# A transformer with expert layers on eight cores: choice of two experts in parts, weights turned once, last search spread out, results turned in their own layer

## The chip, the cores and the metric

The kernel runs as one program on all 8 cores of one Trainium2 chip. Cores 0 to 3 (one die) compute the first batch row, cores 4 to 7 the second. The metric is the device time of the slowest core, in microseconds (us).

## The reference

Four layers, each with half a feed-forward part, an attention, and the feed-forward part again, all as residuals on x [2, 1024, 128], every part on a layer norm of x:

```
x = x + 0.5 * ffn_l(norm(x)); x = x + attn_l(norm(x)); x = x + 0.5 * ffn_l(norm(x))      for l = 0..3
ffn_0: relu(x W1 + b1) W2 + b2, hidden 512
ffn_1: p = softmax(x Wr) over 8 experts; the two largest, divided by their sum, are the weights;
       y = sum_e weight_e * (silu(x Wg_e) * (x Wu_e)) Wd_e, hidden 512
ffn_2: the same with hidden 256, and the weights are softmax(p1, p2) of the two largest probabilities
ffn_3: each expert takes the T*2/8 = 256 tokens of its row with the largest p;
       y[token] += p * gelu(x W1_e) W2_e, hidden 512
attn_0: retention; attn_1: softmax in a window of 128 with slopes; attn_2: gated linear; attn_3: random features
```

All products count in float32. Each is computed as three TensorE products of parts (high*high + low*high + high*low), a part being a float32 rounded to fp32r and what is left over.

## The kernel before

**Stages.** The work is a row of stages, each one block of five instruction streams (TensorE, VectorE, ScalarE, POOL and SyncE, which issues the DMAs) ending in a barrier: load, ffn, retention, ffn, moe1, window attention, moe1, moe2, gated attention, moe2, moe3, feature attention, moe3. In the moe parts every core computes all 1024 tokens of its row; in the last, `own_choice_stage` (L1251), only its own 256. Ahead of each stage stands a norm stage: `norm_stage` (L154), where x doesn't yet hold the result of the stage before, or `normalise_stage` (L304). At some stage starts the semaphores are cleared first, which all engines wait for.

**Norm stage.** The result of the stage before lies in `yT` (y_features), features by tokens, in SBUF. TensorE turns it with eight 128x128 transposes into PSUM (`nc_t`, L387), or after an attention multiplies it with the output weights (L191). VectorE adds it to x, two tiles at a time (L216), and makes the statistics; ScalarE and POOL normalise; TensorE turns xn; `keep_busy` (L110) gives TensorE products of the identity that nothing reads.

**Gated stages** (`gated_experts_stage`, L1000; two of moe1 with NC = 4, two of moe2 with NC = 2). The loop runs over chunks k: 8 experts x 2 groups of 512 tokens x NC pieces of 128 hidden features, so 64 or 32 chunks. Per chunk: TensorE `ups(k)`, 6 matmuls of 128x512 for gate and up into one of three PSUM slots, three chunks ahead of `down(k)`, 3 matmuls. Between them ScalarE `silu` (L1141), VectorE `full` (L1161), ScalarE `hidden_high` (L1148), VectorE `hidden_low` (L1165). After NC chunks a step is done: VectorE multiplies with the token's weight for this expert (`scaled`, L1181), POOL adds it to yT (L1231). The first steps' results (2 in moe1, 4 in moe2) are stashed by ScalarE, since their weights aren't there yet, and weighed later (L1172). The last add to yT is VectorE's (L1219).

**Weights of the products.** They arrive by DMA in raw form. ScalarE rounds the high parts (`round_weights`, L1126), POOL subtracts for the low parts (`low_of_weights`, L1226), for three experts ahead (RING = 3). `round_weights` runs after chunk k's own work in ScalarE's order; `rounded_at` (L1052) says from which chunk an expert is rounded. `ups` of a new expert waits for `w_split`.

**Router** (`router_programs`, L469). TensorE makes the logits, VectorE the probabilities (Exp on ScalarE at L544), then `first_choice`, `second_choice` and `weights` on VectorE, small steps on 128x64 and 128x8, each waiting for the one before through a semaphore (`Chain`). In mode "softmax" (moe2) ScalarE takes an Exp of the difference (L548). These parts stand by hand between the first chunks' `make_full` and `make_low`: first choice, full 0, full 1, low 0, second choice, full 2, low 1, full 3, low 2, weights. At chunk TURN_AT = 5 TensorE turns the weights, eight transposes, into the PSUM slot of chunk 8; VectorE copies them in two halves (L704, `take_turned`), and `ups(8)` waits for both. SyncE stores them to memory (L523) and loads each expert's row of weights back, spread over the partitions (L1067).

**moe3** (`choice_experts_stage`, L743). As above with Gelu and no gate, and 6 matmuls a chunk. Which tokens an expert takes is found by a search of 8 rounds over the probabilities' bits, 16 trial values each; then the ties are ordered, and the weights turned and copied (L623).

**The last stage** (L1251). 16 half experts k, 256 hidden features each on the core's own 256 tokens. In step k = 0 to 7 stands round k of the search: VectorE counts above the trials (`open_round`, L562, all 1024 tokens), TensorE sums over partitions (`sum_round`, L570, ahead of `ups(k + 2)`), VectorE keeps (`close_round`, L576). Steps 8 and 9 take the least value and the sides, order the equal ones (L596 to L600) and make the weights (`take_weights`, L607 to L1464). Results wait in a stash, are turned (L387) and weighed into x (L1475), from step 10 on; the output goes at L1310.

## Time and profile before

| | us |
|---|---|
| median of 3 runs | 1371.03 |
| lowest and highest run | 1370.83, 1389.34 |
| profiled execution, its own time | 1364.25 |
| its span (core 7, the slowest) | 1362.4 |
| spans of cores 0 to 6 | 1355.8, 1350.3, 1355.3, 1353.5, 1350.4, 1359.2, 1356.4 |
| mean granted clock of TensorE, core 7 (others 0.938 to 0.945) | 0.934 |

The rows further down are of core 7. The profiled execution is one of its own, beside the three timed ones. The stages that the text speaks of stand in its span at: first moe1 130.5 to 274.8, second moe1 398.4 to 544.8, first moe2 552.7 to 634.4, second moe2 887.8 to 972.3, moe3 981.9 to 1096.0, the last 1300.0 to 1362.4, each norm stage in the 8 us before the stage that follows it.

### The profile page before, as it was taken

How to read it: one execution, taken by the hardware profiler on the slowest of the kernel's cores; microseconds unless marked ns; L12 is line 12 of the kernel's file. 1: busy time of each engine (PE TensorE's matmuls, PEld its weight loads, DVE VectorE, ACT ScalarE, POOL GpSimd, SP SyncE). 2: the span in 40 equal slices, each digit the busy share in tenths (PEclk: the TensorE clock that was granted, in tenths of full speed). 3: DMA queues.
4: the chain of work that ended last, by engine and by line, in shares of the span. 5: the costliest groups of instructions: out<-in, count | busy, mean ns of one | idle time of the engine just before them, and what ended most of it. 6: DMA issues, size and time to landing. Idle time of an engine off the chain costs nothing. (4 is left out here: it accounts for less than half of the span.)

```text
span 1362.4 us, 21085 instructions; the slowest of 8 cores (1350.3 to 1362.4 us)
## 1 busy us (share of the span) xinstructions
PE 1184.3 (87%) x7557; PEld 963.8 (71%) x7557; DVE 906.5 (67%) x1837; ACT 700.7 (51%) x1365; POOL 438.7 (32%) x413
## 2 busy tenths in 40 slices
PE   7799899978888999897389999689889969999877
PEld 6467688745566887676377777677668658888766
DVE  3455788778967887687454545568785964554476
ACT  3205666569985664764332222266578743434264
POOL 0111354103223541363343443127466630000062
PEclk9789999997999999999599999789899989999968
DMA  2102610030036000331100000033213020000030
GB/s 57 51 2 73 212 43 1 1 93 2 2 99 205 1 1 1 94 124 48 56 1 1 1 1 1 16 85 118 64 69 125 1 99 1 1 2 1 1 124 5
DMA packets 34760, 64.13 MB, mean 47 GB/s; under 512 B 5816, under 2 KB 16568, under 8 KB 34400
## 3 DMA queue, kind: packets, MB, share of 16 engines
q1 hardware_dynamic: 34656, 62.78, 14.7%
q8 instruction: 60, 0.98, 0.3%
q14 instruction: 44, 0.36, 0.1%
HBM read 62.48 MB, written 0.29 MB: 46 GB/s over the span
## 5 line engine op out<-in xcount | busy, mean ns | idle before, releaser
L1533 PE MATMUL banks<-moe_a_xn_high,moe_a_w_up_high 128*128 128x512 f32 x256 | 102.0, 398 | 7.3 <-DVE moe_a_combT L704 4.3
L1534 PE MATMUL banks<-moe_a_xn_low,moe_a_w_up_high 128*128 128x512 f32 x256 | 101.3, 396 | 0.0
L1535 PE MATMUL banks<-moe_a_xn_high,moe_a_w_up_low 128*128 128x512 f32 x256 | 101.2, 395 | 0.0
L1141 ACT ACTIVATE moe_b_silu<-banks 128x512 f32<-128x512 f32 x96 | 57.5, 599 | 75.2 <-PE banks L1535 74.7
L1141 ACT ACTIVATE moe_a_silu<-banks 128x512 f32<-128x512 f32 x96 | 57.5, 599 | 71.0 <-PE banks L1535 70.6
L1161 DVE TENSOR_TENSOR moe_b_full<-moe_b_silu,banks 128x512 f32<-128x512 f32 x96 | 65.8, 686 | 39.4 <-ACT moe_b_silu L1141 36.5
L1161 DVE TENSOR_TENSOR moe_a_full<-moe_a_silu,banks 128x512 f32<-128x512 f32 x96 | 65.6, 685 | 35.8 <-ACT moe_a_silu L1141 33.1
L1165 DVE TENSOR_TENSOR moe_a_hidden_low<-moe_a_full,moe_a_hidden_high 128x512 fp32r<-128x512 f32 x96 | 85.8, 894 | 0.4 <-ACT moe_a_hidden_high L1148 0.2
L1165 DVE TENSOR_TENSOR moe_b_hidden_low<-moe_b_full,moe_b_hidden_high 128x512 fp32r<-128x512 f32 x96 | 85.7, 893 | 0.2 <-ACT moe_b_hidden_high L1148 0.2
L1533 PE MATMUL banks<-moe_b_xn_high,moe_b_w_up_high 128*128 128x512 f32 x192 | 77.4, 403 | 6.6 <-DVE moe_b_combT L704 4.3
L113 PE MATMUL banks<-ident 128*128 128x128 f32 x388 | 64.7, 315 | 17.8 <-PEq L83 11.1
L1534 PE MATMUL banks<-moe_b_xn_low,moe_b_w_up_high 128*128 128x512 f32 x192 | 77.1, 401 | 0.0
L1533 PE MATMUL banks<-moe_a_hidden_high,moe_a_w_down_high 128*128 128x512 f32 x160 | 66.0, 412 | 12.6 <-DVE moe_a_hidden_low L912 4.8
L1535 PE MATMUL banks<-moe_b_xn_high,moe_b_w_up_low 128*128 128x512 f32 x192 | 76.8, 400 | 0.0
L113 PEld LDWEIGHTS banks<-ident 128*128 128x128 f32 x388 | 58.1, 226 | 20.2 <-issue 14.5
L2126 ACT ACTIVATE window_chunks_expd<-window_chunks_biased,window_chunks_low 128x256 f32<-128x256 f32 (+1 forms) x128 | 63.4, 537 | 0.3 <-DVE window_chunks_low L2072 0.2
L1535 PE MATMUL banks<-moe_a_hidden_high,moe_a_w_down_low 128*128 128x512 f32 x160 | 63.0, 394 | 0.0
L1534 PE MATMUL banks<-moe_a_hidden_low,moe_a_w_down_high 128*128 128x512 f32 x160 | 62.9, 393 | 0.0
L1148 ACT CAST moe_a_hidden_high<-moe_a_full 128x512 fp32r<-128x512 f32 x96 | 58.9, 613 | 7.2 <-DVE moe_a_full L1161 7.2
L1533 PEld LDWEIGHTS banks<-moe_a_xn_high,moe_a_w_up_high 128*128 128x128 f32 x256 | 48.9, 191 | 19.3 <-POOL moe_a_w_up_low L1226 5.1
L1148 ACT CAST moe_b_hidden_high<-moe_b_full 128x512 fp32r<-128x512 f32 x96 | 58.8, 613 | 6.6 <-DVE moe_b_full L1161 6.6
L1533 PE MATMUL banks<-moe_b_hidden_high,moe_b_w_down_high 128*128 128x512 f32 (+1 forms) x128 | 50.3, 393 | 12.0 <-DVE moe_b_hidden_low L1447 5.6
(555 smaller groups left out, 3338.5 us busy)
## 6 DMA issues: line engine op xcount, KB each, us to landing
moe_a_weight<-weights_by_expert SPq DMA_DIRECT2D x24, 512.0 KB, 10.0
moe_b_weight<-weights_by_expert SPq DMA_DIRECT2D x16, 512.0 KB, 10.1
moe_a_raw_up<-in_moe_up SPq DMA_DIRECT2D x2, 1024.0 KB, 11.6
moe_a_raw_down<-in_moe_down SPq DMA_DIRECT2D x2, 1024.0 KB, 13.7
window_slope<-in_win_slope SPq DMA_DIRECT2D x1, 2048.0 KB, 9.9
moe_b_raw_up<-in_moe_up SPq DMA_DIRECT2D x2, 1024.0 KB, 10.4
moe_b_raw_down<-in_moe_down SPq DMA_DIRECT2D x2, 1024.0 KB, 12.5
moe_a_raw_up<-in_moe_up SPq DMA_DIRECT2D x3, 512.0 KB, 7.0
```

What stands on the lines that cost most here:

```text
L113: pe.matmul(chip.psum[:, 7, 3 * P:4 * P], chip.ident[:, :], chip.ident[:, :], start=True, stop=True)
L1141: act.activation(silu[:, k % 2, :], up_slot(k, 0), ACT.Silu).then_inc(silu_done, 1)
L1148: act.copy(hidden[0][:, (k - 1) % HB, :], full[:, (k - 1) % 2, :]).then_inc(high_done, 1)
L1161: dve.tensor_tensor(full[:, k % 2, :], silu[:, k % 2, :], up_slot(k, 1), ALU.mult).then_inc(full_done, 1)
L1165: dve.tensor_tensor(hidden[1][:, k % HB, :], full[:, k % 2, :], hidden[0][:, k % HB, :].bitcast(F32), ALU.subtract).then_inc(low_done, 1)
L1533: pe.matmul(out, w_high, x_high, start=first, stop=False)
L1534: pe.matmul(out, w_high, x_low, start=False, stop=False)
L1535: return pe.matmul(out, w_low, x_high, start=False, stop=last)
L2126: act.activation(expd[r % 2][:, h, blocks_of(first), :], biased[r % 2][:, h, blocks_of(first), :], ACT.Exp, bias=low[:, r % 2, h:h + 1], s ...
```

## The change

- The choice of two experts is cut into six parts (mark first, take first, mark second, take second, shares, weights), which stand one by one between the `full` and `low` of chunks 0 to 5. In moe2 the softmax of two probabilities comes from a Silu in place of an Exp, with some steps on VectorE, and is asked of ScalarE at k = 4 in place of k = 2.
- The weights are written as 128 x (8 experts x 8 tiles), so that one transpose of 128x64 replaces eight. In the gated stages it stands at chunk 6, ScalarE copies it after chunk 8's `hidden_high`, and `ups(9)` waits for the copy before its second half. In moe3 VectorE makes one copy in place of two.
- POOL makes the high parts itself for the first experts, two in moe2 and one in moe1, by a copy that rounds.
- In all five moe stages before the last, TensorE turns the result within the stage (`turn_result`): plain products with the identity, the last two parts added up in PSUM. Four calls stand before the last down product, twelve and two of `keep_busy` behind it. VectorE's last add and one of POOL's go. The next norm stage has six calls of `keep_busy` in place of eight transposes and four.
- In the last stage the eight rounds stand in steps 0, 1, 3, 4, 6, 7, 9, 10, `sum_round` behind `ups(k + 2)`, ties in steps 11 and 12, weighing from step 13 on. VectorE takes over one copy of rows, and ScalarE rounds the third expert's weights after step 1's work.

The diff, cut to its core (of the choice's routines only the new lines; `choice_experts_stage` gets the same turning as `gated_experts_stage`):

```diff
...
+def tokens_of_result(chip, t):
+    return chip.psum[:, t // 2, t % 2 * P:(t % 2 + 1) * P]
...
+    for t in range(4 * group, 4 * group + 4):
+        features = part[:, (t - 4 * group) * P:(t - 4 * group + 1) * P]
+        mm = pe.matmul(tokens_of_result(chip, t), features, chip.ident[:, :], start=first and t % 2 == 0, stop=not first,
+                       skip_group_check=True)
+    return mm
...
-            if scale is not None:
+            if attended:
...
-            if not attended:
-                keep_busy(pe, chip, 4)
+            else:
+                keep_busy(pe, chip, 6)
...
                 if scale is not None:
-                    dve.wait_ge(y_turned, q + 1)
+                    if attended:
+                        dve.wait_ge(y_turned, q + 1)
...
+    combT = st.sb("combT", [E * TILES, P])
+    by_expert = st.sb("by_expert", [P, E, TILES])
+    turned_weights = chip.psum[0:E * TILES, turned_at, 0:P]
...
     def on_sync(sp):
-        sp.wait_ge(comb_copied, 4 if mode == "choice" else 2)
-        sp.dma_start(chip.weights_by_expert, combT[:, :]).then_inc(stored, 16)
+        sp.wait_ge(comb_copied, 3 if mode == "choice" else 1)
+        sp.dma_start(chip.weights_by_expert.rearrange("e (j p) -> (e j) p", p=P), combT[:, :]).then_inc(stored, 16)
         sp.wait_ge(stored, 16)
...
     def on_tensor_turn(pe):
         pe.wait_ge(comb_ready, 1)
+        if mode != "choice":
+            nc_t(pe, turned_weights, by_expert[:, :, :].rearrange("p e t -> p (e t)"), chip).then_inc(comb_turned, 1)
+            return
...
-        act.activation(part[:, :], part[:, :], ACT.Exp).then_inc(exp_done, 1)
+        act.activation(share[:, :], part[:, :], ACT.Silu).then_inc(exp_done, 1)
...
         pe.wait_ge(chosen_steps, 3)
-        for t in range(TILES):
-            turn = nc_t(pe, chip.psum[0:E, turned_at + t // 4, t % 4 * P:(t % 4 + 1) * P], chosen[:, t, :], chip)
-            if t % 4 == 3:
-                turn.then_inc(comb_turned, 1)
+        nc_t(pe, turned_weights, by_expert[:, :, :].rearrange("p e t -> p (e t)"), chip).then_inc(comb_turned, 1)
     def copy_chosen(dve):
-        for h in range(2):
-            dve.wait_ge(comb_turned, 3 + h)
-            dve.tensor_copy(combT[:, h * GROUP:(h + 1) * GROUP], chip.psum[0:E, turned_at + h, :]).then_inc(comb_copied, 1)
-    CHOSEN = 4 + (7 if mode == "sum" else 6)
+        dve.wait_ge(comb_turned, 3)
+        dve.tensor_copy(combT[:, :], turned_weights).then_inc(comb_copied, 1)
...
+    def mark_best(dve, value):
+        chosen.done(dve.tensor_reduce(value[:, :], prob[:, :, :], AX_X, ALU.max))
+        chosen.done(dve.tensor_tensor(rank[:, :, :], prob[:, :, :], each(value), ALU.is_ge))
+        chosen.done(dve.tensor_tensor(rank[:, :, :], rank[:, :, :],
+                                      descending[:, :].unsqueeze(1).to_broadcast([P, TILES, E]), ALU.mult))
+    def take_marked(dve, selected):
+        chosen.done(dve.tensor_reduce(part[:, :], rank[:, :, :], AX_X, ALU.max))
+        chosen.done(dve.tensor_tensor(selected[:, :, :], rank[:, :, :], each(part), ALU.is_ge))
+    def mark_first(dve):
+        mark_best(dve, best)
+    def take_first(dve):
+        take_marked(dve, first)
         if mode == "sum":
+            chosen.done(dve.tensor_copy(pick[:, :, :], prob[:, :, :]))
+        chosen.done(dve.scalar_tensor_tensor(prob[:, :, :], first[:, :, :], -2.0, prob[:, :, :], ALU.mult, ALU.add))
+    def mark_second(dve):
+        mark_best(dve, best2)
+    def take_second(dve):
+        take_marked(dve, second)
         if mode == "softmax":
+            dve.scalar_tensor_tensor(part[:, :], best[:, :], 1.0, best2[:, :], ALU.add, ALU.subtract).then_inc(shifted, 1)
+    def shares_of_two(dve):
         if mode == "sum":
+            chosen.done(dve.tensor_tensor(share[:, :], best[:, :], best2[:, :], ALU.add))
+            chosen.done(dve.reciprocal(share[:, :], share[:, :]))
+            chosen.done(dve.tensor_tensor(first[:, :, :], first[:, :, :], second[:, :, :], ALU.add))
         else:
             dve.wait_ge(exp_done, 2)
+            chosen.done(dve.reciprocal(share[:, :], share[:, :]))
+            chosen.done(dve.tensor_tensor(part[:, :], part[:, :], share[:, :], ALU.mult))
+            chosen.done(dve.tensor_scalar(part[:, :], part[:, :], math.e, 1.0 - math.e, ALU.mult, ALU.add))
+            chosen.done(dve.reciprocal(part[:, :], part[:, :]))
+            chosen.done(dve.tensor_scalar(share[:, :], part[:, :], -1.0, 1.0, ALU.mult, ALU.add))
+    def weights_of_two(dve):
+        by_tile = by_expert[:, :, :].rearrange("p e t -> p t e")
+        if mode == "sum":
+            chosen.done(dve.tensor_tensor(pick[:, :, :], pick[:, :, :], each(share), ALU.mult))
+            dve.tensor_tensor(by_tile, pick[:, :, :], first[:, :, :], ALU.mult).then_inc(comb_ready, 1)
+        else:
+            chosen.done(dve.tensor_tensor(first[:, :, :], first[:, :, :], each(part), ALU.mult))
+            chosen.done(dve.tensor_tensor(second[:, :, :], second[:, :, :], each(share), ALU.mult))
+            dve.tensor_tensor(by_tile, first[:, :, :], second[:, :, :], ALU.add).then_inc(comb_ready, 1)
+    def take_turned(act):
+        act.wait_ge(comb_turned, 1)
+        act.copy(combT[:, :], turned_weights).then_inc(comb_copied, 1)
     on_vector = (probabilities, repeat_trials, take_rows) if mode == "choice" else (
...
-                add(2 * n, n % GROUPS, stash[:, n, :])
+                add(min(2 * n, STEPS - STASHED + n - 2), n % GROUPS, stash[:, n, :])
...
-                if n < STEPS - STASHED - 1:
+                if n < STEPS - STASHED - 2:
...
-    TURN_AT = 5
+    TURN_AT = 6
+    BY_POOL = 2 if NC == 2 else 1
...
-            return 0 if e == 0 else 3 * e - 2 if e < RING else (e - RING + 1) * EXPERT + 3
+            return 3 * e - (5 if NC == 2 else 2) if e < RING else (e - RING + 1) * EXPERT + 3
...
-                if k == TURN_AT + SLOTS_UP:
-                    pe.wait_ge(comb_copied, 2)
                 for u in range(2):
+                    if k == TURN_AT + SLOTS_UP and u == 1:
+                        pe.wait_ge(comb_copied, 1)
...
+                if k == CHUNKS - 1:
+                    pe.wait_ge(full_done, CHUNKS)
+                    pe.wait_ge(added, STEPS - 2)
+                    turn_result(pe, chip, chip.yT[:, tokens(0)], 0, first=True)
                 down(k)
+            pe.wait_ge(added, STEPS - 1)
+            turn_result(pe, chip, chip.yT[:, tokens(1)], 1, first=True)
+            pe.wait_ge(scaled_done, STEPS - stashed - 1)
+            turn_result(pe, chip, scaled[:, (STEPS - 2 - stashed) % 2, :], 0, first=False)
+            keep_busy(pe, chip, 2, bank=5)
+            pe.wait_ge(scaled_done, STEPS - stashed)
+            turn_result(pe, chip, scaled[:, (STEPS - 1 - stashed) % 2, :], 1, first=False)
...
-                for e in range(E):
+                for e in range(BY_POOL, E):
...
-                if k == 2 and mode == "softmax":
+                if k == 4 and mode == "softmax":
...
+                if k == TURN_AT + 2:
+                    route_scalar[2](act)
...
             probabilities(dve, meanwhile=lambda dve: split_x(1))
-            first_choice(dve)
+            mark_first(dve)
             make_full(0)
+            take_first(dve)
             make_full(1)
             make_low(0)
-            second_choice(dve)
+            mark_second(dve)
             make_full(2)
             make_low(1)
+            take_second(dve)
             make_full(3)
             make_low(2)
-            weights(dve)
             for k in range(4, CHUNKS + 1):
                 if k < CHUNKS:
                     make_full(k)
                 make_low(k - 1)
-                if k == TURN_AT + 2:
-                    take_turned(dve)
+                if k == 4:
+                    shares_of_two(dve)
+                if k == 5:
+                    weights_of_two(dve)
...
-            y = chip.yT[:, tokens((STEPS - 1) % GROUPS)]
-            dve.wait_ge(scaled_done, STEPS - stashed)
-            dve.wait_ge(added, STEPS)
-            dve.tensor_tensor(y, y, scaled[:, (STEPS - 1 - stashed) % 2, :], ALU.add)
...
-                    pool.wait_ge(w_high, n + 1 + (0 if e == 0 else 3 * e - 2))
+                    if e < BY_POOL:
+                        if n == 0:
+                            wait_matrices(pool, chip, e, all_in)
+                        pool.tensor_copy(high, raw).then_inc(high_by_pool, 1)
+                        pool.wait_ge(high_by_pool, n + 1 + e)
+                    else:
+                        pool.wait_ge(w_high, n + 1 + 3 * (e - BY_POOL))
                     pool.tensor_tensor(low, raw, high.bitcast(F32), ALU.subtract).then_inc(w_split, 1)
...
-                n = step - stashed
+                n = step - stashed if step < STEPS - 2 else -1
...
-        SEARCHED = ROUNDS
+        ORDERED = 3 * ROUNDS // 2 - 1
...
             for k in range(STEPS):
-                if k < SEARCHED:
-                    sum_round(pe, k)
                 if k + 2 < STEPS:
                     ups(k + 2)
+                if k % 3 < 2 and k // 3 * 2 + k % 3 < ROUNDS:
+                    sum_round(pe, k // 3 * 2 + k % 3)
+                if k == ORDERED:
+                    turn_least(pe)
+                if k == ORDERED + 1:
+                    order_equals(pe)
                 down_product(k)
-                if k == SEARCHED:
-                    turn_least(pe)
-                if k == SEARCHED + 1:
-                    order_equals(pe)
...
-            take_rows(act, 0)
-            high_of_weights(2)
             for k in range(STEPS):
                 activate(k)
                 e = k // HALVES
+                if k == 1:
+                    high_of_weights(2)
                 if k % HALVES == 1 and e >= 1:
...
+            take_rows(dve, 0)
...
                 low_of_hidden(k)
-                if k < SEARCHED:
-                    close_round(dve, k)
-                    if k < SEARCHED - 1:
-                        open_round(dve, k + 1)
-                elif k == SEARCHED:
+                if k % 3 < 2 and k // 3 * 2 + k % 3 < ROUNDS:
+                    i = k // 3 * 2 + k % 3
+                    close_round(dve, i)
+                    if i < ROUNDS - 1:
+                        open_round(dve, i + 1)
+                elif k == ORDERED:
                     take_sides(dve)
-                elif k == SEARCHED + 1:
+                elif k == ORDERED + 1:
                     take_weights()
-                elif k in (SEARCHED + 2, SEARCHED + 3, SEARCHED + 6):
-                    e = {SEARCHED + 2: 0, SEARCHED + 3: 2, SEARCHED + 6: 4}[k]
+                elif k > ORDERED + 1:
+                    e = (k - ORDERED - 2) * 2
                     weigh(e)
                     weigh(e + 1)
...
```

## Rows read from the trace of the kernel before

**Rows 1.** the page, part 1: busy time, share of the span, instructions
```profile
PE 1184.3 (87%) x7557; PEld 963.8 (71%) x7557; DVE 906.5 (67%) x1837; ACT 700.7 (51%) x1365; POOL 438.7 (32%) x413
```

**Rows 2.** the windows, slowest core: us, busy (x) PE PEld DVE ACT POOL, PEclk, DMA
```profile
130.50:151.00 20.50, 17.07 (x77) 12.69 (x77) 18.51 (x37) 15.39 (x27) 9.37 (x8) 1.00 0.92 280
160.00:270.00 110.00, 110.00 (x487) 91.09 (x486) 88.75 (x123) 67.78 (x125) 41.39 (x29) 1.00 0.11 39
276.20:284.50 8.30, 8.00 (x54) 7.68 (x54) 5.14 (x29) 4.96 (x12) 1.79 (x4) 0.79 0.71 173
902.20:905.60 3.40, 3.40 (x9) 2.65 (x8) 2.69 (x7) 2.34 (x5) 1.03 (x1) 0.50 0.00 0
```

**Rows 3.** the page, part 5: line engine op, shapes, count, busy, idle before, releaser
```profile
L1533 PE MATMUL banks<-moe_a_xn_high,moe_a_w_up_high 128*128 128x512 f32 x256 | 102.0, 398 | 7.3 <-DVE moe_a_combT L704 4.3
...
L1533 PE MATMUL banks<-moe_b_xn_high,moe_b_w_up_high 128*128 128x512 f32 x192 | 77.4, 403 | 6.6 <-DVE moe_b_combT L704 4.3
```

**Rows 4.** timeline, first moe1 stage: start, length, engine, line, op, [idle before]
```profile
151.70 1.03 PE L387 MATMUL banks<-ident,moe_a_comb 128*8 128x128 f32 x8
...
153.85 1.27 DVE L704 COPY moe_a_combT<-banks 8x512 f32<-8x512 f32 x2
...
155.26 0.47 PE L1533 MATMUL banks<-moe_a_xn_high,moe_a_w_up_high 128*128 128x512 f32 x1 [2.53 <-DVE moe_a_combT L704]
```

**Rows 5.** timeline, start of the first moe1 stage
```profile
134.79 0.23 DVE L658 TENSOR_TENSOR moe_a_rank<-moe_a_prob,moe_a_best 128x64 f32<-128x64 f32 x1
...
138.25 1.29 POOL L1226 TENSOR_TENSOR moe_a_w_up_low<-moe_a_raw_up,moe_a_w_up_high 128x512 fp32r<-128x512 f32 x1 [0.73 <-ACT moe_a_w_up_high L1126]
...
138.54 1.09 DVE L658 TENSOR_TENSOR moe_a_rank<-moe_a_prob,moe_a_best 128x64 f32<-128x64 f32 x1
...
142.52 0.50 PE L1533 MATMUL banks<-moe_a_hidden_high,moe_a_w_down_high 128*128 128x512 f32 x1 [1.70 <-DVE moe_a_hidden_low L1165]
```

**Rows 6.** timeline, first moe2 stage: its start and the first use of a weight
```profile
558.06 0.74 POOL L1226 TENSOR_TENSOR moe_a_w_down_low<-moe_a_raw_down,moe_a_w_down_high 128x256 fp32r<-128x256 f32 x1 [4.36 <-ACT moe_a_w_down_high L1126]
...
560.27 1.28 ACT L548 ACT_TABLE_LOAD   x1
...
562.90 1.28 ACT L1141 ACT_TABLE_LOAD   x1
...
563.94 0.53 PE L1533 MATMUL banks<-moe_a_xn_high,moe_a_w_up_high 128*128 128x512 f32 x1 [2.69 <-POOL moe_a_w_up_low L1226]
...
590.30 1.23 DVE L1172 TENSOR_TENSOR moe_a_stash<-moe_a_stash,moe_a_weight 128x512 f32<-128x512 f32 x1
```

**Rows 7.** timeline: a plain product after attention; end of moe1, start of the next stage
```profile
103.33 2.02 PE L191 MATMUL banks<-w_out,y_features 128*128 128x128 f32 x16 [0.57 <-PEq L83]
...
273.38 0.69 DVE L1181 TENSOR_TENSOR moe_a_scaled<-banks,moe_a_weight 128x512 f32<-128x512 f32 x1 [1.11 <-issue]
...
274.11 0.69 DVE L1219 TENSOR_TENSOR y_features<-y_features,moe_a_scaled 128x512 f32<-128x512 f32 x1
...
276.27 1.06 PE L387 MATMUL banks<-ident,y_features 128*128 128x128 f32 x8 [2.98 <-PEq L78]
...
276.71 0.42 DVE L216 SCALAR_TENSOR_TENSOR x_residual<-banks,x_residual 128x256 f32<-128x256 f32 x1 [1.91 <-PE banks L387]
```

**Rows 8.** groups by line, VectorE, last stage
```profile
L562 DVE TENSOR_SCALAR_CACHE_REDUCE moe_b_above_all<-moe_b_all_rows,moe_b_trial 128x1024 f32<-128x1024 f32 x8 | 10.2, 1279 | 0.3
```

**Rows 9.** timeline, last stage
```profile
1312.08 4.15 POOL L1321 TENSOR_SCALAR moe_b_x_picked<-x_residual,moe_b_own_share 128x256 f32<-128x256 f32 x4
...
1335.64 0.21 DVE L576 TENSOR_SCALAR moe_b_keep<-banks,moe_b_place 128x1 int32<-128x1 f32 x1
...
1343.67 0.22 DVE L607 SCALAR_TENSOR_TENSOR moe_b_chosen<-banks,moe_b_equal 128x64 f32<-128x64 f32 x1 [3.02 <-PE banks L600]
...
1347.92 0.55 PE L1533 MATMUL banks<-moe_b_hidden_high,moe_b_w_down_high 128*128 128x256 f32 x1 [3.36 <-DVE moe_b_hidden_low L1447]
...
1360.21 0.38 SPq L1310 DMA_DIRECT2D out_x<-moe_b_x_own  x1
```

89 lines of the change are left out of this document (30 added, 59 removed).

## Prediction

> **What bounds the kernel now.** I read the page's first lines, then the stages as windows, then each stall in the order of time. TensorE is busy 1184.3 of 1362.4 us [rows 1], and in the body of a gated stage it never stops: 110.00 busy in 110.00 us, 487 matmuls, so 0.226 each at full clock [rows 2]. There the other engines have room (VectorE 88.75 of 110), and removing their work buys nothing. The change can only win where TensorE waits or runs at the lower of its two clock levels: at the start of a gated stage, at the turn of the weights, between stages, and in the last stage. The profiled execution took 1364.25 us, 1.9 more than its span; the median of the three runs is 1371.03. The sum is made against 1364.25 and carried over as a share.
>
> **1. One transpose of the weights, copied by ScalarE.** Before, TensorE does eight transposes (1.03 us) and then stands 2.53 us until VectorE has ended two copies of 8x512 (1.27 for both), 151.70 to 155.26 [rows 4]. Over two stages of each name the page adds the idle that this copy released up to 4.3 + 4.3 us [rows 3], and four times 1.03 for the transposes makes 4.1: 12.7 us. After, one transpose costs 1.03/8 = 0.13, and its copy (64x128) stands on ScalarE behind a rounding, while TensorE has the next down product and the first half of the next up product (3 + 3 matmuls, 1.4 us) before it asks for it. Bounds: nothing waits (gain 12.2); the copy stands behind one 0.6 us activation and one 0.6 rounding and TensorE waits 0.6 in each stage (gain 9.8). ScalarE has spare time here, so I take 0.3 to 0.4 us a stage for transpose and wait: **-11.1**. The store to memory goes out one chunk (2.0 us) later and so do the loads of the weights. The first use in moe2 comes at 590.30 [rows 6]; the old copy ended at 576.5 there, and store and load (10.1 us from issue to landing) took some 12 of the 13.8, so the later store uses the slack up to about nothing; the first weights may come a little late for VectorE, but TensorE goes on from stashed results. In moe1, with twice the chunks per expert, it is far off. In the second moe1 stage this stop is followed by a stretch at the lower clock of nine matmuls, like the one of the last row of [rows 2]: granted 0.50, nine in 3.40 us and the rest of the ninth, some 0.2 each too much, 1.8 lost. It may stay (0) or go (-1.8): **-1.3**.
>
> **2. The choice in parts (both moe1 stages).** VectorE is busy 18.51 of 20.50 us here [rows 2]; the router's small steps (0.2 to 0.3 us) come in lumps between the products' `full` and `hidden_low`, and TensorE waits 1.70 us for `hidden_low` [rows 5], with four smaller waits around it of 0.3 to 1.2: about 5 us late in all by the fifth down product. After, the same steps are in six parts, the last after chunk 5. VectorE's total is unchanged, so what was late by total stays late; only the lumps are smoothed and two parts leave the crowded stretch. Bounds per stage: 0, and 5.0. Two parts of some three to five steps of 0.25 are about 1.5 us, and I take that: **-3.0** for two stages.
>
> **3. The start of moe2 (two stages).** TensorE waits 2.69 us at 563.94 for POOL's low part, and POOL had waited for ScalarE, which had two table loads of 1.28 us (L548, L1141) in front of its roundings [rows 6]. The change takes both table loads out (Silu for Exp, so the table stays) and lets POOL round experts 0 and 1 itself. POOL's queue is then four pairs of copy and low. A low of 128x256 is 0.74 [rows 6]; a copy is not in the trace, the nearest being a POOL multiply of 128x256, 4.15/4 = 1.04 [rows 9]; below it, as with one input instead of two, half of the low, 0.4. From 553.7 on, four pairs are done between 558.3 and 560.9, and TensorE wants the second expert at about 560.7: the wait goes, mostly. What is late next is VectorE. While POOL reads, a VectorE step with two inputs in SBUF stands: L658 took 1.09 us against 0.23 at 134.79, begun 0.3 after a POOL low and ended 0.1 after it [rows 5]. More POOL work in these 8 us, with the choice there too, gives VectorE 2 to 3.5 us of such stands. So of the 2.86 gap and of the 1.8 us that nine matmuls at half clock cost after it [rows 2], I count 1.5 per stage, bounds +2 (POOL's copies at 1.04 and each held) and -4.5: **-3.0**.
> The Trainium skill says the same of the shared ports ("SBUF — State Buffer", SBUF: two separate sides): the pair is locked for a whole instruction, and a VectorE op with two SBUF inputs waits out a GpSimd op that reads SBUF. The row above agrees, and by that rule alone this part would be worth about nothing.
>
> **4. Results turned in their layer (five stages).** Before, after the last down product: scaling 0.69, then an add 0.69, end at 274.80; the next stage begins 1.4 us later, where it clears semaphores, with eight transposes, 1.06, the first add to x at +0.49 [rows 7]. After, 16 calls of plain matmul against the identity do the turn and the last two adds in PSUM. One call is two passes: 2.02/16 x 2 = 0.25 by the row, 0.23 between starts [rows 7]. Four calls come before the last down product (it waited 0.2 for `hidden_low` anyhow, so +0.5), then 4 + 4 + 2 (keeping busy) + 4 = 14 calls, 3.1 us, where 1.38 + latency stood, 1.5: the stage ends 1.1 to 1.9 later, five stages **+8.3**. In return the next stage's first add needs no transpose, -0.1 to -0.6 (sum -1.8), and TensorE, at the lower clock there (0.79 [rows 2]), has less in front of the first transposes of xn, some -0.4 in four stages (-1.7): net **+4.8**. Bounds: +3 if the calls hide in the wait for scaling, +8.3 if the next stage gives nothing back.
> The skill's "TensorE: Matmul & The Clock Gate" (Terms) puts transposing at four times faster for FP32. By it a plain call would be four transposes of 0.13, 0.52, and 14 calls 7.3 us in place of 3.1, this part 20 us dearer. Here 0.13 stands against 0.25 [rows 7]: two, not four.
>
> **5. moe3 with the choice.** One transpose for eight and one copy for two: the old eight took 1.03 between products, as in [rows 4]: **-0.8** (bounds -0.5 and -1.5, as VectorE gets 0.6 back).
>
> **6. The last stage.** Eight rounds of the search, 1.28 us on VectorE each for the comparison [rows 8] and 2.04 with the rest, stand one per half expert. The last closes at 1335.64, the weights begin at 1343.67, TensorE waits 3.36 us at 1347.92, and seven half experts remain. The output goes at 1360.2 [rows 9]. After, rounds stand in two of three steps, so three more half experts are done in the search's time. A group of three costs VectorE two rounds of 2.04 plus three lows of 0.7 to 0.8 and some 1.2 of stands for POOL's lows: 7.6. Four groups less the last free step, with a start 0.9 earlier (one copy less in front), end at 1338 to 1340 against 1335.6. Then least, sides, order (2.1) and weights (3.4) as before: 1346; five steps remain instead of seven to nine, the last output near 1353: **-7.0**. Bounds: -10 (groups at 6.8), -3 (each later group held by POOL like the round that took 4.7 us between closings).
>
> Sum: -11.1 - 1.3 - 3.0 - 3.0 + 4.8 - 0.8 - 7.0 = **-21.4 us**; 1364.25 to 1342.9, -1.57%. On 1371.03: **1349.5 us**. That is inside the 2% (27.4 us) which is about what a measurement of this kernel can tell from no change.
>
> **Rivals.** (a) *The starts come free*: VectorE's stands don't grow, parts 2 and 3 give 3 to 4.5 us in each of four stages, 14 instead of 6, the last stage 9: -31, **1340**. For it: both table loads and the lumps really go. Against: VectorE has no idle time there at all. (b) *The ends and POOL eat the gain*: part 4 at +8.3, parts 2 and 3 together at 0, the last stage -5: -10, **1361**. For it: VectorE's 1.09 us row; and a search that takes eleven steps can be held more often. (c) *The clock*: slower than before. If, after the new short stops at the starts and the tail's thin stretch of small calls, TensorE runs at its lower level for longer, each matmul of 512 columns costs 0.2 us more [rows 2]. It decides from 107 more such matmuls (21.4/0.2), 22 in each of five stages, 9 us of each at half clock; with 35 in each it is -21.4 + 35, 1377.9, and **1385** on the median. For it: nine such matmuls follow a stop of 2.69 us. Against: the stops become fewer, and the first moe1 stage took 1.70 at a granted 1.00. (d) *It does not do what it says*: the one copy comes late on ScalarE and TensorE loses 1.5 a stage on the turn: -16.8, **1354**; within the forecast's own range.
>
> **Chances.** Forecast with (d), -16 to -27: 0.53. (a), over 27: 0.24. (b), -16 to 0: 0.17. (c): 0.06, two thirds of it beyond 2%. Faster by over 2% is (a): 0.24; slower by over 2%: 0.04; within: 0.72. The range 1338 to 1361 (-33 to -10) leaves out (c), a third of (b) and a quarter of (a): 0.18.
>
> **What would show it.** In a gated stage: one L387 transpose, a ScalarE copy of combT, no PE wait over 0.5 us on it. In moe2: no table load after L1141's, PE's first wait for w_up_low under 0.5, but a wait for `full` or `hidden_low`. At stage ends: 14 calls over 3.1 us after the last down product. In the last stage: the search ends near 1339 less what came before, five steps after the weights. Wrong would be: waits of over 2 us left at the starts, calls of 0.5 us at the ends, or a granted clock under 0.95 in a gated stage.

## The result

| | before | after |
|---|---|---|
| median of 6 runs, us | 1372.03 | 1358.51 |
| profiled execution, us (its span) | 1364.25 (1362.4) | 1356.03 (1354.2) |
| ratio, 95% interval | | 0.9886 [0.9857, 0.9915] |

The kernel became 1.1% faster, about 15.6 us (11.7 to 19.6 by the interval); 1.57%, 21.4 us, was forecast. The ratio is of the fast runs alone, those in which no die was slowed at a lower granted clock, while the medians are of all six runs.

The first lines and groups of the page of the kernel after, against [rows 1, 3] (the line numbers have moved: L1586 to L1588 are L1533 to L1535 of before):

```profile
PE 1199.7 (89%) x7686; PEld 978.1 (72%) x7686; DVE 902.3 (67%) x1828; ACT 692.7 (51%) x1354; POOL 432.1 (32%) x418
...
L1586 PE MATMUL banks<-moe_a_xn_high,moe_a_w_up_high 128*128 128x512 f32 x256 | 102.1, 399 | 0.6 <-ACT moe_a_full L932 0.5
...
L1586 PE MATMUL banks<-moe_b_xn_high,moe_b_w_up_high 128*128 128x512 f32 x192 | 77.8, 405 | 0.0
```

The idle ahead of the up products, 7.3 and 6.6 us before, is 0.6 and 0: TensorE's wait for the turned weights is gone, and of that for POOL's low parts at most 0.5 us is left in a stage. Here is the turn in the timeline of the first moe1 stage, and the start of the first moe2 stage:

```profile
154.88 0.27 PE L400 MATMUL banks<-ident,moe_a_by_expert 128*64 128x128 f32 x1
...
155.38 0.26 ACT L729 COPY moe_a_combT<-banks 64x128 f32<-64x128 f32 x1
...
155.69 0.50 PE L1586 MATMUL banks<-moe_a_xn_high,moe_a_w_up_high 128*128 128x512 f32 x1
...
551.03 0.90 POOL L1273 CAST moe_a_w_up_high<-moe_a_raw_up 128x256 fp32r<-128x256 f32 x1
...
552.01 0.74 POOL L1277 TENSOR_TENSOR moe_a_w_up_low<-moe_a_raw_up,moe_a_w_up_high 128x256 fp32r<-128x256 f32 x1
...
552.15 0.69 DVE L651 TENSOR_TENSOR moe_a_prob<-moe_a_prob,moe_a_share 128x64 f32<-128x64 f32 x1
...
552.70 0.40 POOL L1273 CAST moe_a_w_up_high<-moe_a_raw_up 128x256 fp32r<-128x256 f32 x1
...
556.91 0.47 PE L1586 MATMUL banks<-moe_a_hidden_high,moe_a_w_down_high 128*128 128x512 f32 x1 [0.45 <-DVE moe_a_hidden_low L1211]
```

The copy of the weights takes 0.26 us on ScalarE and ends at 155.64. TensorE's next product begins at 155.69, with no wait in its row (before: 2.53, [rows 4]), so the cover was enough by 0.05. At the start of moe2 TensorE's longest wait in the first ten us is 0.45, for `hidden_low`; L651 took 0.69 beside a POOL step; the same step of the kernel before took 0.23 here.

The end of the first moe1 stage, against [rows 7]. x8 are the eight passes of four calls:

```profile
270.69 1.05 PE L164 MATMUL banks<-ident,y_features 128*128 128x128 f32 x8
...
272.04 0.40 PE L1588 MATMUL banks<-moe_a_hidden_high,moe_a_w_down_low 128*128 128x512 f32 x1
272.27 1.05 PE L164 MATMUL banks<-ident,y_features 128*128 128x128 f32 x8
...
273.16 1.06 PE L164 MATMUL banks<-ident,moe_a_scaled 128*128 128x128 f32 x8
...
274.50 1.06 PE L164 MATMUL banks<-ident,moe_a_scaled 128*128 128x128 f32 x8
...
277.03 0.42 DVE L229 SCALAR_TENSOR_TENSOR x_residual<-banks,x_residual 128x256 f32<-128x256 f32 x1 [3.81 <-PEq L79]
```

Four calls take 0.89 from start to start of the next, 0.22 each, as forecast. The next stage's first add is at its very start.

The last stage, against [rows 9]. VectorE's waits, and rows behind the first of them (L582 is the last step of a round's comparison, L588 the sum on TensorE, L594 the first step of VectorE that uses it):

```profile
DVE moe_b_keep L594 <- PE banks L588: 7.3, 3, 3.1
DVE moe_b_chosen L625 <- PE banks L618: 2.9, 1, 2.9
```

```profile
1308.32 0.15 DVE L582 TENSOR_SCALAR moe_b_enough<-moe_b_count 128x1 f32<-128x1 f32 x1
...
1309.16 0.58 PE L1586 MATMUL banks<-moe_b_hidden_high,moe_b_w_down_high 128*128 128x256 f32 x1 [0.66 <-DVE moe_b_hidden_low L1498]
...
1311.68 0.41 PE L1588 MATMUL banks<-moe_b_xn_own_high,moe_b_w_up_low 128*128 128x256 f32 x1
1311.89 0.42 PE L588 MATMUL banks<-moe_b_enough,moe_b_same_row 128*128 128x1 f32 x2
...
1312.35 0.22 DVE L594 TENSOR_SCALAR moe_b_keep<-banks,moe_b_place 128x1 int32<-128x1 f32 x1 [2.64 <-PE banks L588]
...
1336.49 0.21 DVE L594 TENSOR_SCALAR moe_b_keep<-banks,moe_b_place 128x1 int32<-128x1 f32 x1
...
1352.01 0.38 SPq L1361 DMA_DIRECT2D out_x<-moe_b_x_own  x1
```

This stage starts at 1291.58 (1300.08 before), so the search ends 44.9 us into it, not 35.6, and the output goes at 60.4, as before (60.1). The round's comparison was ready at 1308.47. TensorE then waited for `hidden_low`, made six down and six up products of 0.21 us each at a granted 0.50, and came to the sum at 1311.89. VectorE waited three times for such a sum, 7.3 us in all (5.9 to 7.5 on the eight cores).

**Stage by stage.** For each core the time from the stage's first router product to its last down product was read in the timeline. In each of the five stages before the last, "ends" is from there to the last turned pair of xn in the next stage; for the last stage the output's DMA is the end. Medians over the cores on which no stretch at a granted clock of 0.81 (described further down) falls into the stage; "after" is from its second profile, c1_after, since in the first one such a stretch stood in each of the five stages.

| us | moe1 a | moe1 b | moe2 a | moe2 b | moe3 | ends, sum | last, to output |
|---|---|---|---|---|---|---|---|
| before | 142.3 | 144.4 | 78.9 | 79.9 | 110.5 | 51.4 | 58.7 |
| after | 138.7 | 138.7 | 74.0 | 75.0 | 110.3 | 52.7 | 59.4 |
| e10 (ends as before) | 138.4 | 138.4 | 73.1 | 73.1 | 110.1 | 51.1 | 56.9 |

The differences add up to -3.6 - 5.7 - 4.9 - 4.9 - 0.2 + 1.3 + 0.7 = -17.3 us, near the timed 15.6. The last stage's +0.7 is uncertain by about 1: its length was 58.7 in the median of one profile of the kernel before and 60.3 in that of the other.

The 75.0 of the second moe2 stage hides two lengths: 73.9 to 74.0 on four cores, 76.1 to 77.3 on the other four. There VectorE waits 1.5 to 2.1 us for the tokens' weights to come back from memory, and TensorE's next down product 1.3 to 1.9 for VectorE. On core 3 of c1_after:

```profile
907.31 0.69 DVE L1227 TENSOR_TENSOR moe_b_scaled<-banks,moe_b_weight 128x512 f32<-128x512 f32 x1 [1.81 <-DMA moe_b_weight<-weights_by_expert]
...
908.10 0.47 PE L1586 MATMUL banks<-moe_b_hidden_high,moe_b_w_down_high 128*128 128x512 f32 x1 [1.63 <-issue]
```

No core of the first profile before has such a wait. The store of the weights goes out 20.6 us into both moe2 stages, the first load back at 22.0 to 22.6 in the first and at 23.9 to 25.5 in the second; what held it there is open.

### The profile page after: what moved, and what is told of

The parts are those of the page before. It is cut to its first block and busy times, and to the rows that moved or that the text cites. A ratio compares the mean times of both kernels' runs of the same rounds, so it can differ in the third digit from the quotient of the medians.

```text
span 1354.2 us, 21327 instructions; the slowest of 8 cores (1343.2 to 1354.2 us)
## 1 busy us (share of the span) xinstructions
PE 1199.7 (89%) x7686; PEld 978.1 (72%) x7686; DVE 902.3 (67%) x1828; ACT 692.7 (51%) x1354; POOL 432.1 (32%) x418
## 5 line engine op out<-in xcount | busy, mean ns | idle before, releaser
L1586 PE MATMUL banks<-moe_a_xn_high,moe_a_w_up_high 128*128 128x512 f32 x256 | 102.1, 399 | 0.6 <-ACT moe_a_full L932 0.5
L1588 PE MATMUL banks<-moe_a_xn_high,moe_a_w_up_low 128*128 128x512 f32 x256 | 101.0, 395 | 0.0
L114 PE MATMUL banks<-ident 128*128 128x128 f32 x432 | 68.5, 301 | 23.5 <-PEq L84 12.0
L1586 PE MATMUL banks<-moe_b_xn_high,moe_b_w_up_high 128*128 128x512 f32 x192 | 77.8, 405 | 0.0
L1586 PE MATMUL banks<-moe_a_hidden_high,moe_a_w_down_high 128*128 128x512 f32 x160 | 67.3, 421 | 11.8 <-DVE moe_a_hidden_low L948 5.0
L1588 PE MATMUL banks<-moe_b_xn_high,moe_b_w_up_low 128*128 128x512 f32 x192 | 76.9, 401 | 0.0
L1587 PE MATMUL banks<-moe_b_xn_low,moe_b_w_up_high 128*128 128x512 f32 x192 | 76.9, 400 | 0.0
L1588 PE MATMUL banks<-moe_a_hidden_high,moe_a_w_down_low 128*128 128x512 f32 x160 | 64.0, 400 | 0.0
L1586 PE MATMUL banks<-moe_b_hidden_high,moe_b_w_down_high 128*128 128x512 f32 (+1 forms) x128 | 51.0, 399 | 13.5 <-DVE moe_b_hidden_low L1498 7.1
L1586 PEld LDWEIGHTS banks<-moe_a_xn_high,moe_a_w_up_high 128*128 128x128 f32 x256 | 48.9, 191 | 12.7 <-DVE moe_a_full L1207 0.9
## 6 DMA issues: line engine op xcount, KB each, us to landing
moe_a_raw_down<-in_moe_down SPq DMA_DIRECT2D x2, 1024.0 KB, 13.1
```

The source lines that it names most:

```text
L114: pe.matmul(chip.psum[:, bank, 3 * P:4 * P], chip.ident[:, :], chip.ident[:, :], start=True, stop=True)
L1586: pe.matmul(out, w_high, x_high, start=first, stop=False)
L1587: pe.matmul(out, w_high, x_low, start=False, stop=False)
L1588: return pe.matmul(out, w_low, x_high, start=False, stop=last)
```

## The experiments

**The kernels unchanged, again: c0_before and c1_after.** In the first profile after, matmuls of 512 columns start every 0.263 us in stretches of 7 to 15 us on all eight cores, of one length on the cores of die 0 and on each pair of die 1; the profile before had none.

> The kernel before, unchanged, profiled once more on the chip that runs the others. In the profile after the change all eight cores have stretches of 9 to 15 us in the moe stages in which TensorE's matmuls of 512 columns start every 0.263 us in place of 0.227, at a granted clock of 0.81; the profile before has none. Theory T (the change brings them, by leaving TensorE no pause): none here, and some in the other runs of this call. Rival C (chip or moment): here too, about as many as in the others. From the first router product to the last down product of a stage, medians of the eight cores, both expect 142.3, 144.4, 78.9, 79.9, 110.5 and, for the last stage, 56.8 us, C up to 2 us more per stretch.

> The kernel after, unchanged, beside the kernel before on one chip. The stretches in which 512 columns take 0.263 us have stood in the unchanged kernel before as well, on another chip. Theory C (they come with chip and moment): they stand in both here, at no fixed stage, and stages that none touches take 138.8, 138.9, 74.0, 74.0, 110.3 and 57 us to the last down product, as in the runs so far. Theory T: the kernel after has clearly more of them, and its lead of 1.1% goes. The ratio to the kernel before 0.98 to 0.995.

The window 160 to 200 us of c0_before, core 4 and core 7 (columns as in [rows 2]):

```profile
160.00:200.00 40.00, 40.00 (x154) 33.30 (x153) 26.53 (x40) 22.75 (x43) 15.70 (x12) 0.81 0.22 62
```

```profile
160.00:200.00 40.00, 40.00 (x178) 33.11 (x177) 31.75 (x46) 27.20 (x50) 20.31 (x14) 1.00 0.24 91
```

Same kernel, same moment, same busy TensorE: 154 matmuls against 178. On cores 4 and 5 of c0_before this held for the whole first moe1 stage, which took 160.3 us in place of 142.3, on cores 0 and 1 for most of the second. So the stretches are no product of the change, and theory C stands as far as this goes. In c1_after four cores had one in the first moe1 stage (156.7 us), the others none; the ratio on this chip was 0.9885 [0.9802, 0.9967], the same as in the result. Whether the kernel after, which gives TensorE fewer pauses, draws more of them isn't settled: the number differs from run to run by more than between the kernels.

**The search's sum: e1_sum_ahead and e6_sums_early.**

```diff
-                if k + 2 < STEPS:
-                    ups(k + 2)
                 if k % 3 < 2 and k // 3 * 2 + k % 3 < ROUNDS:
                     sum_round(pe, k // 3 * 2 + k % 3)
+                if k + 2 < STEPS:
+                    ups(k + 2)
```

> The kernel after with one thing moved: in the last stage the sum of a search round stands ahead of the up products of step k + 2 again, not behind them. Theory S (each round's sum is held by up products that wait for POOL's low weights and run at half clock): VectorE's waits for the sum of 2.6, 3.1 and 1.6 us fall under 1, the search ends 5 to 8 us earlier in its stage, and router to last down product of the last stage falls from 58.0 to 50 to 53 us; the kernel gains 5 to 8 us on the kernel after (1358.5 to about 1352). Rival V (VectorE is the bound, held by POOL's low parts): the waits move elsewhere and the stage stays within 1.5 us of 58.0.

VectorE's wait for the sum fell from 7.3 to 1.7 us on core 7, longest 0.9:

```profile
DVE moe_b_keep L594 <- PE banks L588: 1.7, 2, 0.9
```

The search ended 41.4 to 43.5 us into the stage (42.5 to 45.0 after), and the output went at 57.0 on three cores and 59.0 on five, after 58.0 to 60.5 in the first profile after. Router to last down product was 57.0: the direction of theory S, but 1 to 2 us, not 5 to 8, and inside what V allowed. The whole kernel's time (1377.7, median of 4, beside 1394.6 of before) is no measure of it.

Where the rest went shows in VectorE's rows. From the first comparison to the last close of the search, on core 4 of the kernel after and on cores 0 and 1 of e1:

```profile
1300.60:1336.70 36.10, 27.32 (x152) 24.81 (x152) 27.78 (x58) 21.19 (x40) 20.38 (x17) 0.76 0.05 18
```

```profile
1294.40:1327.00 32.60, 22.34 (x150) 20.55 (x149) 28.72 (x58) 21.08 (x39) 21.13 (x17) 0.89 0.04 15
1303.20:1337.20 34.00, 22.75 (x146) 21.22 (x147) 31.19 (x57) 20.70 (x39) 20.95 (x17) 0.85 0.02 8
```

VectorE is busy 77% of the time in the kernel after, and 88% and 92% in e1. It makes nearly as many steps in each (57 or 58); they take longer, since more of them stand beside POOL's low parts. On core 4 of e1 the same step of 128x1 takes 0.16 alone and 1.21 beside one:

```profile
1334.45 0.16 DVE L579 TENSOR_TENSOR moe_b_trial<-moe_b_low,moe_b_trials 128x1 int32<-128x1 int32 x1
...
1338.07 1.27 POOL L1385 TENSOR_TENSOR moe_b_w_up_low<-moe_b_raw_up,moe_b_w_up_high 128x512 fp32r<-128x512 f32 x1
1338.16 1.21 DVE L579 TENSOR_TENSOR moe_b_trial<-moe_b_low,moe_b_trials 128x1 int32<-128x1 int32 x1
```

An estimate of these stands takes, for each step of the search, its time above the shortest of its kind in the same search: 3.2 to 4.2 us on the cores of before, 3.5 to 6.4 after, 7.2 to 9.8 in e1. So V's mechanism is there too: what the waits for the sum gave back (they are 1.7 to 2.8 us in e1) went in part into stands beside POOL.

```diff
+                summed = (0, 1, 2, 4, 5, 7, 8, 10)
+                if k in summed:
+                    sum_round(pe, summed.index(k))
                 if k + 2 < STEPS:
                     ups(k + 2)
-                if k % 3 < 2 and k // 3 * 2 + k % 3 < ROUNDS:
-                    sum_round(pe, k // 3 * 2 + k % 3)
```

> The kernel after with the sum of each search round on TensorE as early as its data is there: in steps 0, 1, 2, 4, 5, 7, 8, 10, ahead of the ups. Rounds are closed on VectorE where they were. With the sums ahead of the ups but in the round's own step the output went out 57.0 us (two cores looked at: 59.0) after the last stage's router, against 60.5 after the change and 58.7 or 60.1 before. Theory S2 (what was left of the waits for the sum, 0.9 and 0.8 us, stood behind down products that wait for two lows): no wait of VectorE for the sum over 0.3 us, output at 55 to 57. Rival V (VectorE is full, and POOL's low parts hold it): 57 to 59, no better.

Output at 56.5, 56.9, 56.9, 58.7, 58.8, 58.8, 60.9 and 61.0: no better than e1, and waits of up to 1.0 us for the sum stayed on core 2. S2 falls, and V's 57 to 59 fits most cores. No run took POOL's low parts out of the search, so how much of the time they set stays open.

**The last stage as before: e2_own_before** (its four edits undone).

> The kernel after with the last stage as before the change (a round in each of steps 0 to 7, its sum ahead of the ups). Theory: the last stage's part of the change costs 1 to 2 us in place of the 7 predicted as gain; router to last down product 56.8 here against 58.0 after, and from there to the output 3.6 as before. Rival: the last stage is longer because of what came before it (clock, arrival of weights), then it stays at 58 here too.

Output at 58.7 to 60.7, median 60.2; router to last down product 58.2, the rival's number and not the theory's 56.8. In the kernel before the output went at 58.6 to 60.4, median 58.7, and in c0_before the median was 60.3. Over all profiles whose last stage is that of before (3, with 24 cores) the mean is 59.8, over all with that of after (7, with 56 cores: 58.0 to 62.0) 59.7. So the spread search is neither a gain nor a loss, and not the 1 to 2 us of loss that was expected here.

The lengths are discrete, and in two of the forms the granted clock of TensorE in the stage's first 8 us goes with them. Cores 0 and 1 of e1, output at 57.0 and 59.0:

```profile
1285.30:1293.30 8.00, 5.44 (x31) 5.05 (x32) 5.32 (x15) 5.73 (x9) 2.85 (x3) 0.67 0.83 279
```

```profile
1293.60:1301.60 8.00, 6.50 (x28) 6.14 (x29) 4.75 (x15) 5.16 (x8) 2.30 (x2) 0.50 0.91 314
```

| granted clock, first 8 us | before, c0_before: output at (cores) | e1, e10: output at (cores) |
|---|---|---|
| 0.65 to 0.71 | 58.6 to 58.7 (5) | 56.7 to 57.0 (9) |
| 0.50 | 60.1 to 60.4 (11) | 59.0 (7) |

At like clock the spread search with its sum ahead, as in e1, gains on the kernel before: 1.1 to 1.4 us at 0.50, 1.6 to 2.0 at 0.65 and more. The kernel after does not split so cleanly: 58.0 to 61.7 and 58.5 to 62.0.

**The turning of results: e3_ends_before** (in the norm stage again, with VectorE's last add and POOL's).

```diff
-                if k == CHUNKS - 1:
-                    pe.wait_ge(full_done, CHUNKS)
-                    pe.wait_ge(added, STEPS - 2)
-                    turn_result(pe, chip, chip.yT[:, tokens(0)], 0, first=True)
                 down(k)
...
+            dve.tensor_tensor(y, y, scaled[:, (STEPS - 1 - stashed) % 2, :], ALU.add)
```

> The kernel after with the results turned in the next norm stage again (eight transposes there, VectorE's last add and POOL's in the moe stage). Theory E: from the router to the last down product each of the five stages is 0.5 us shorter than after, as the four calls ahead of it go, and from the last down product to the last turned xn it is 8.5 to 11.0 as before, against 9.9 to 11.3 after: 2 us in all back, and the other way round 4 if the prediction's +4.8 was right. Rival N (the turning in the layer pays for itself, ends -1.5 to +1.5 net): within 1.5 us of the kernel after in the sum of the five stages and their ends.

Without it moe2 took 73.2 and 73.1, moe3 110.1. With e10 (below), on whose eight cores no stretch at 0.81 fell into these stages, in place of c1_after: -0.3 - 0.3 - 0.9 - 1.9 - 0.2 to the last down product, -1.6 at the ends. The turning costs 5.2 us: more than theory E's 2, near the prediction's 4.8, and N falls. It is 4.2 if the second moe2 stage is taken from the cores of c1_after without the late weights (73.9 to 74.0); no core of e10 has them late, and whether the turning makes them so is not shown.

**The start of moe2: e4_act_rounds and e8_exp.**

```diff
-    BY_POOL = 2 if NC == 2 else 1
+    BY_POOL = 0
```

> The kernel after, with ScalarE rounding the weights of all experts again, as before the change; the Silu in place of the Exp stays. In cores that no stretch at 0.81 touched, router to last down product takes 138.8, 138.9, 74.0 and 74.0 us in the gated stages after the change (78.9 and 79.8 in moe2 before). Theory P (POOL's own copies are what frees the start of moe2): moe2 goes back by 1.5 to 4 us, to 75.5 to 78, and TensorE waits for w_up_low again. Rival T (the two table loads alone did it): moe2 stays within 0.5 us of 74.0. moe1 is within 0.7 us of 138.8 in both.

moe2 took 74.2 and 75.7 (after: 74.0, 75.0), as T said. But moe1 took 139.9 and 139.9, 1.2 more in each stage, where both theories had expected no more than 0.7: there POOL's own copies are worth something.

```diff
-        act.activation(share[:, :], part[:, :], ACT.Silu).then_inc(exp_done, 1)
+        act.activation(part[:, :], part[:, :], ACT.Exp).then_inc(exp_done, 1)
...
-            chosen.done(dve.tensor_tensor(part[:, :], part[:, :], share[:, :], ALU.mult))
```

> The kernel after with the softmax of two from an Exp again (two steps less on VectorE, two table loads of 1.28 us more on ScalarE in each moe2 stage, asked at k = 4). POOL's copies stay. Theory T (the table loads held the roundings of the weights, and with them TensorE, 2.7 and 2.3 us at the start of moe2): moe2 goes from 74.0 to 75 to 77 us where no stretch at 0.81 touches it. Rival P (with the first two experts rounded by POOL, ScalarE has room for two table loads): within 0.5 us of 74.0. moe1 unchanged.

74.3 in the first moe2 stage, with both table loads back on ScalarE (551.95 and 553.98 on core 1, whose stage starts at 540.1). The second had 76.7, among cores that scatter from 74.3 to 80.2: 77.3 to 80.2 on the four where TensorE waited 2.1 to 2.8 us behind late weights, 74.3 to 76.2 on the others. In neither kernel did TensorE wait over 0.5 us for `w_up_low` in the first. So T of e4 and P of e8 hold for the first moe2 stage, and only together do they make sense: either edit alone takes the wait away, the second adds nothing to that. For the second stage P is not shown, as the weights came later than in c1_after, where VectorE waited 2.1 at most, here 3.0.

**The choice in lumps: e5_lumps** (both halves of each choice together, shares and weights ahead of chunk 4).

> The kernel after, with the choice in lumps at its old places (both halves of each choice together, shares and weights ahead of chunk 4; the softmax asked of ScalarE at k = 2). The single transpose and all else stay. Prediction: the parts are worth 1.5 us in each moe1 stage, so 140.3 in place of 138.8 there, and less than 1 us in moe2. Rival: they are worth the whole 5 us by which moe1 was late before (143 to 144), since VectorE's lumps alone stop TensorE. Other rival: nothing, 138.8 within 0.4, since VectorE's total is what counts.

moe1 b 140.1 against 138.7 (in moe1 a all cores had a stretch at 0.81), moe2 75.5 and 76.9 against 74.0 and 75.0. So 1.4 in moe1, as forecast, and 1.5 to 1.9 in moe2, more than forecast. (In moe2 the softmax is also asked of ScalarE earlier, at k = 2.)

**The copy of the turned weights: e9_turn_by_vector.**

```diff
-                    if k == TURN_AT + SLOTS_UP and u == 1:
-                        pe.wait_ge(comb_copied, 1)
+                if k == TURN_AT + SLOTS_UP:
+                    pe.wait_ge(comb_copied, 1)
...
+                if k == TURN_AT + 2:
+                    route_scalar[2](dve)
```

> The kernel after, with the one turned tile of weights copied by VectorE behind chunk 8's low part, as before the change, and TensorE waiting for it ahead of both halves of the next up product. It splits the gain on the turn, 3 us a stage: one transpose for eight is 0.9 of it in either case. Theory W (place and engine of the copy are the rest): each gated stage is 1.5 to 2.5 us longer than after (140.5 to 141.5 in moe1, 75.5 to 76.5 in moe2) and TensorE waits 1.5 to 2 us for combT. Rival N (a copy of 64x128 is short enough anywhere): under 1 us longer.

140.8, 140.9, 77.1, 77.1: 2.1, 2.2, 3.1 and 2.1 more. The copy and TensorE's wait on core 3, one of four waits, two of 2.0 and two of 1.5:

```profile
156.41 0.68 DVE L1209 TENSOR_TENSOR moe_a_hidden_low<-moe_a_full,moe_a_hidden_high 128x512 fp32r<-128x512 f32 x1
157.01 0.28 DVE L729 COPY moe_a_combT<-banks 64x128 f32<-64x128 f32 x1
...
157.43 0.47 PE L1586 MATMUL banks<-moe_a_xn_high,moe_a_w_up_high 128*128 128x512 f32 x1 [2.00 <-DVE moe_a_combT L729]
```

The transpose began at 155.16; the wait is not for the copy's 0.28 us but for its place in VectorE's order, behind `full` and `hidden_low`. W holds. Three things are undone at once, the engine, the place and the wait ahead of the second half only, and they are not told apart. In the first moe2 stage 77.1 came with a granted 0.956; cores 0 and 1, at 1.00, took 75.2 and 75.7, so a part of the 3.1 is a stretch at half clock behind the stop.

**The better version: e7_best and e10_best2** (the turning as before; the sums as in e6 and as in e1).

> The version that the runs so far point to: the kernel after with the sums early in the last stage and the results turned in the next norm stage as before the change. Theory: the turning in the layer costs 1.0 to 1.5 us in each of four gated stages and 0.3 in moe3 by the time to the last down product, and gives 1 us back at the ends, so without it 5 to 6 us less than after, and 2 to 4 less from the last stage: 7 to 10 us faster than the kernel after, a ratio to the kernel before of 0.978 to 0.985 where no core is held at a lower clock. Rival (the clock decides): the stretches at 0.81 come in the more, the fewer pauses TensorE has, and the ratio stays at that of the kernel after, 0.989.

> The kernel after with the results turned in the next norm stage as before, and in the last stage each sum ahead of the ups in the round's own step. Against the kernel after on this chip: 5 to 6 us less in the five stages and their ends (137.3 to 138.4, 137.6 to 138.5, 73.1, 73.1, 110.0), 1 to 3 less in the last: 6 to 9 us, 0.5%, which only the stages can show, since the runs scatter by more. Rival: the last stage gives nothing, 59 to 60.5 from its router to the output.

e7: 138.3, 138.5, 73.3, 73.2, 110.1, output at 56.8 (60.9 on two cores); its runs scattered from 1350.96 to 1418.96. e10: 138.4, 138.4, 73.1, 73.1, 110.1, output at 56.9 (59.0 on two cores), ends 51.1, as expected; its rival, 59 to 60.5 to the output, falls. Summed over the stages as above, that is 25 us less than before and 8 less than after. Its fastest run took 1337.38 us, those of the kernels before and after on the same chip 1363.06 and 1347.61; the runs scatter too widely for an interval, so the stages are the evidence.

## Why the prediction came out as it did

It forecast 1349.5 us in a range of 1338 to 1361; the median was 1358.5, inside, and within 2%, which had 0.72. In part that is luck: the last stage was 7.7 us too good in the forecast, and the other terms together 3.3 too poor. The steps:

| term, us | forecast | measured |
|---|---|---|
| 1: one transpose, copy by ScalarE, clock after it | -12.4 | -13.1 (e9: 9.5; seven transposes less, an estimate of 4 x 7 x 0.13: 3.6) |
| 2, 3: choice in parts, start of moe2 | -6.0 | -9.4 (rest of the four stages; e5 undoes 6.2, with moe1 a taken as moe1 b, and e4 3.3) |
| 4: results turned in their layer | +4.8 | +5.2 (e10 against c1_after) |
| 5: moe3 | -0.8 | -0.4 |
| 6: last stage | -7.0 | +0.7 |

**The step that failed is the last one.** It said: "A group of three costs VectorE two rounds of 2.04 plus three lows of 0.7 to 0.8 and some 1.2 of stands for POOL's lows: 7.6 ... end at 1338 to 1340." The search ended 44.9 us into the stage on the slowest core, where the forecast said 38 to 40. Between the closes of rounds 1, 3, 5 and 7, three steps each, 9.7, 11.9 and 9.1 us passed there. Two things were wrong in the 7.6. A round's sum is TensorE's, and the diff moved it from ahead of the up products to behind them, past six products at half clock; this stood in the diff and had no term, and VectorE waited 7.3 us for it. And the stands for POOL's lows, 1.2 a group or 4.8 in all, were sized too small: with the sum ahead again, in e1, they are 7.2 to 9.8 by the estimate above, and the groups take 7.6, 11.3 and 7.9 on core 4. e1 shows that the place of the sum is 1 to 2 us of the 7.7. For the rest the stands are what its rows show; that they and nothing else make it is argued, not tested. A smaller slip: the forecast let the search start 0.9 earlier by "one copy less in front", while the diff gives VectorE a second copy. The first comparison began 9.1 us into the stage, 9.6 before, on the slowest cores.

**A step that missed within the turn** is that of the late weights: "the first weights may come a little late for VectorE, but TensorE goes on from stashed results". On four of eight cores of c1_after TensorE did not go on in the second moe2 stage, but stood 1.3 to 1.9 us.

**The turn** itself went as forecast: no wait, and the place of the copy and of the wait is its larger part. Its cover was right too, though by little: 1.4 us of products hid a copy of 0.26 that began 0.23 after the transpose ended.

**The starts** gave half as much again. Some 2.4 of the 3.4 us more is a term that the sum did not have, POOL's own rounding in moe1 (e4: 1.2 a stage). The parts were worth the forecast 1.4 in moe1, but 1.5 to 1.9 in moe2 as well, where none was counted. For moe2 the forecast let VectorE's stands behind POOL grow by 2 to 3.5 us; POOL's copies took 0.39 to 0.90 us, two of four near 0.4, and TensorE's longest wait was 0.45. It also read two table loads in front of ScalarE's roundings. Only the first, at 560.27 [rows 6], stood there; the second, at 562.90, came behind the rounding for which POOL waited:

```profile
562.48 0.40 ACT L1126 CAST moe_a_w_up_high<-moe_a_raw_up 128x256 fp32r<-128x256 f32 x1
```

The rule of the Trainium skill ("SBUF — State Buffer", SBUF: two separate sides) describes those stands rightly, 0.69 for a step of 0.23 beside POOL's 0.74; that alone did not decide the stage, as the result it gave (about nothing) was not the measured one.

**The turned results** cost what was forecast, by nearly the forecast rows: 0.22 a call, ends 0.6 and 1.4 longer after moe1, shorter by 0.9 after moe3. The other rule of the Trainium skill, FP32 transposes four times as fast as plain products ("TensorE: Matmul & The Clock Gate", Terms), would have had four calls take 2.1 us; they took 0.89.

**Rivals.** (a) asked for 14 us at the starts and 9 in the last stage: 9.4 and none. (b) had the starts at 0 and the last stage at -5, and its 1361 is the nearest to the median, for wrong reasons. (c) foresaw matmuls at 1.2 GHz; what came were stretches at a granted 0.81, between the two levels and nearer 2.4 GHz, and the unchanged kernel has them as well. (d) fell with TensorE's wait gone, though its -16.8 us is the nearest to the measured -15.6. The measured gain is 5.8 us less than forecast. Of that the table's terms make 4.4; the other 1.4 lies between the stages and the timed ratio, within its interval.

## What to carry to other kernels

When a diff moves an instruction on one engine past others (here a sum of two tiny matmuls past six products), price it by what those others wait for, not by their own length. Work that hides a wait is found by asking where in the waiting engine's order the release stands: a copy of 0.26 us cost 2 us in VectorE's order, behind a longer step, and nothing in ScalarE's. Where two edits aim at one wait, undo each alone before crediting both. A wait that an edit takes away can come back as longer steps elsewhere: look at the busy time too. Plain products put into a stage that TensorE bounds cost it their full time: here the older form was 4 to 5 us better.

## What the hardware did that was not expected

TensorE ran for 7 to some 150 us at a time at a granted 0.81, between its two levels of 1.2 and 2.4 GHz, the cores of a pair or a die together, with products of 512 columns every 0.263 us in place of 0.227, in both kernels. The first such stretch on core 4 of the profile after begins at 165 us, 17 us after TensorE's last wait in the stage (147.88); on core 4 of c0_before the stage ran so from 8 us after its start on. A whole moe1 stage at that rate takes 18 us more (160.3 against 142.3 in c0_before, 156.7 against 138.7 in c1_after), more than the entire change brought.

The Trainium skill ("TensorE: Matmul & The Clock Gate", Seeing it yourself) tells of a current limit that takes a whole die to 13/16 of the clock, 0.8125. The trace's 0.81 agrees in size; here it also came to pairs of cores (0 and 1, 4 and 5 in c1_after) while the other pair of the die was at full clock.

POOL rounds a 128x256 tile by a copy in 0.39 to 0.90 us. A VectorE step on 128x1 took 1.21 us beside a POOL step of 1.27, and 0.16 without one. The last stage of one kernel has discrete lengths 1.5 to 2 us apart, and in two of its forms (that of before and that of e1) they go with the granted clock of its first 8 us, 0.50 or 0.65 and more.
